# One schedule of an attention kernel against another: where the values, the alignments and the tail of the mixing stand

## The diff under test

The values are projected in the period in which their unit attends, after the second scores, and not in the one before. Keys come after the transposes of the probabilities. The alignments move from the second, third and fourth period that a round counts from zero to the first, second and third: one in each period that attends layer 0. An alignment's transposes follow the mixing on TensorE, and their copy to SBUF moves from VectorE to ScalarE. What ScalarE, GpSimd and VectorE do with a result in PSUM has a step of its own now (`natural_out`, `queries_out`, ...), with another place in the order. Banks 4 to 6 are shared in another way. In the mixing's tail a multiplication into `att` and an addition into `res` become four `scalar_tensor_tensor` for each row block, which read PSUM, scale and add; the second scores wait for `res`.

```diff
--- before.py
+++ after.py
@@ -153,9 +151,9 @@
 
 
         BANK_MIX = 2
-        BANK_NATURAL, BANK_ROW, BANK_AL_X = 4, 4, 4
-        BANK_Q, BANK_V = 5, 5
-        BANK_K, BANK_AL_SCORES = 6, 6
+        BANK_NATURAL, BANK_K, BANK_AL_X = 4, 4, 4
+        BANK_Q, BANK_AL_SCORES = 5, 5
+        BANK_V, BANK_ROW = 6, 6
         BANK_ZT, BANK_FF = 7, 7
         AL_CW = slice(D, 2 * D)
 
...
@@ -223,11 +244,15 @@
                     k = l * CHAINS + c - back
                     return unit(it + k // PER_ROUND if k < 0 or k >= PER_ROUND else it, k % PER_ROUND // CHAINS, k % CHAINS)
 
-                project, attend, feed, coming, aligned = at(0), at(1), at(2), at(-1), at(2)
+                project, attend, feed, coming = at(0), at(1), at(2), at(-1)
                 if coming is not None and coming.l > 0:
                     coming = None
-                if aligned is not None:
-                    aligned = unit(aligned.it + 1, 0, aligned.c) if aligned.l == 0 else None
+                aligned = None
+                k = l * CHAINS + c
+                if k == 1:
+                    aligned = unit(it, 0, 2)
+                elif k in (2, 3):
+                    aligned = unit(it + 1, 0, k - 2)
 
                 def step(name, u):
                     if u is not None:
@@ -236,39 +261,46 @@
                 step("align_split", aligned)
                 step("scores_0", attend)
                 step("maxes_0", attend)
-                step("natural", project)
                 step("scores_1", attend)
                 step("spread", feed)
                 step("exps_0", attend)
+                step("values", attend)
                 step("maxes_1", attend)
+                step("exps_1", attend)
+                step("natural", project)
+                step("queries", project)
                 step("center", feed)
-                step("exps_1", attend)
-                step("queries", project)
-                step("keys", project)
-                step("encode_first", coming)
                 step("norm", feed)
+                step("natural_out", project)
+                step("norm_out", feed)
+                step("values_out", attend)
                 step("turn_0", attend)
                 step("turn_1", attend)
                 step("turn_2", attend)
                 step("turn_3", attend)
                 step("norm_parts", feed)
+                step("queries_out", project)
+                step("keys", project)
                 step("row", project)
-                step("values", project)
+                step("keys_out", project)
+                step("row_out", project)
+                step("feed", feed)
+                step("feed_out", feed)
                 step("align_scores", aligned)
+                step("leak", feed)
                 step("align_probs", aligned)
-                step("feed", feed)
-                step("align_turn", aligned)
-                step("leak", feed)
                 step("encode", feed)
                 step("mix", attend)
+                step("align_turn", aligned)
                 step("align_out", aligned)
+                step("encode_first", coming)
 
             def rounds(it):
                 for l in range(LAYERS):
                     for c in range(CHAINS):
                         period(it, l, c)
 
-            for c in range(CHAINS):
+            for c in range(2):
                 first = unit(0, 0, c)
                 for name in ("align_split", "align_scores", "align_probs", "align_turn", "align_out"):
                     do(name, first)
...
@@ -376,34 +406,28 @@
                     mm = pe.transpose(ps[0:T_CTX, BANK_AL_SCORES, s * P:(s + 1) * P], align_p[:, s, :], ident[:])
                 mm.then_inc(al_pt_mm, 1)
 
-            def behind(u):
-
-                return u.it * PER_ROUND + (u.c + CHAINS - PER_ROUND)
-
             def align_out(u):
                 pe.wait_ge(xhi_rd, u.b + 1)
                 pe.wait_ge(xlo_rd, u.b + 1)
 
                 pe.wait_ge(th_rd, u.b * DT)
-                if isinstance(u.it, int) and u.it == 0:
-                    pass
-                else:
-                    pe.wait_ge(row_rd, behind(u))
-                pe.wait_ge(al_pt_rd, u.b + 1)
+                if projected_with(u) is not None:
+                    pe.wait_ge(kraw_rd, projected_with(u) * DT)
                 for m in range(DT):
                     for k in range(DT):
                         three(bank2(BANK_AL_X)[:, m, :], wa_hi[:, k, m * P:(m + 1) * P], wa_lo[:, k, m * P:(m + 1) * P],
                               xt_hi[:, k, :], xt_lo[:, k, :], k == 0, False)
+                    if m == 0:
+                        pe.wait_ge(al_pt_rd, u.b + 1)
                     mm = pe.matmul(bank2(BANK_AL_X)[:, m, :], cw[0:T_CTX, m * P:(m + 1) * P], align_pt[0:T_CTX, :],
                                    start=False, stop=True)
                 mm.then_inc(al_x_mm, 1)
 
             def natural(u):
 
-                pe.wait_ge(row_rd, u.n)
-                if u.l == 1 or (u.l == 0 and isinstance(u.it, int) and u.it == 0):
-                    if not (isinstance(u.it, int) and u.it == ROUNDS):
-                        pe.wait_ge(th_rd, aligned_before(u) * DT)
+                pe.wait_ge(kraw_rd, u.n * DT)
+                if aligned_last(u) is not None:
+                    pe.wait_ge(th_rd, aligned_last(u) * DT)
                 if u.l == 0:
                     pe.wait_ge(x0_rd, u.b * DT + DT)
...
@@ -450,7 +465,7 @@
 
             def row(u):
 
-                pe.wait_ge(nat_rd, u.n + 1)
+                pe.wait_ge(v_rd, u.n)
                 if u.l == 0:
                     pe.wait_ge(ckeep_rd, u.b * 2 + 2)
                 else:
@@ -462,7 +477,7 @@
 
             def values(u):
 
-                pe.wait_ge(q_rd, u.n + 1)
+                pe.wait_ge(row_rd, u.n + 1)
                 a_hi, a_lo = (ct_hi, ct_lo) if u.l == 0 else (enc_hi, enc_lo)
                 for b, (t, n) in enumerate(key_blocks(u.l)):
                     out = bank2(BANK_V)[0:n, b, :]
@@ -489,7 +504,7 @@
 
             def scores_1(u):
 
-                pe.wait_ge(att_rd, u.n * ST)
+                pe.wait_ge(res_rd, u.n * ST)
                 scores(u, 1)
 
             def turn(u, j):
...
@@ -565,6 +580,11 @@
                                    bias=align_nmax[:, s:s + 1], accum_out=align_sum[:, s:s + 1]).then_inc(al_e_rd, 1)
                 act.activation(cw[0:T_CTX, :], ps[0:T_CTX, BANK_AL_SCORES, AL_CW], ACT.Copy).then_inc(cw_rd, 1)
 
+            def align_turn(u):
+                act.wait_ge(al_pt_mm, u.b + 1)
+                act.wait_ge(al_x_mm, u.b)
+                act.activation(align_pt[0:T_CTX, :], ps[0:T_CTX, BANK_AL_SCORES, 0:S], ACT.Copy).then_inc(al_pt_rd, 1)
+
             def align_out(u):
                 act.wait_ge(al_x_mm, u.b + 1)
                 act.wait_ge(x0_rd, u.b * DT)
...
@@ -796,25 +813,25 @@
                 dve.tensor_scalar(var[:, s:s + 1], mv[:, s, 1:2], D / (D - 1.0), None, ALU.mult).then_inc(var_rd, 1)
 
             def mix(u):
-                att_h = att[:].rearrange("p s (h d) -> p s h d", h=HEADS)
-
                 def mixed(s):
                     return ps[:, BANK_MIX + s, 0:HEADS * VH].rearrange("p (h d) -> p h d", h=HEADS)
 
                 for s in range(ST):
+
+                    recip = ps[:, BANK_MIX + s, HEADS * VH:HEADS * VH + HEADS]
                     dve.wait_ge(av_mm, u.n * ST + (s + 1))
-                    dve.reciprocal(rsum[:, s], mixed(s)[:, :, DH]).then_inc(rsum_rd, 1)
+                    dve.reciprocal(recip, mixed(s)[:, :, DH]).then_inc(rsum_rd, 1)
                     if s == 1:
                         stats(u, 0)
                     dve.wait_ge(rsum_rd, u.n * ST + (s + 1))
-                    dve.tensor_tensor(rscale[:, s], rsum[:, s], keep_q[u.c][:, s:s + 1].broadcast_to([P, HEADS]), ALU.mult).then_inc(rscale_rd, 1)
+                    dve.tensor_scalar(rscale[:, s], recip, keep_q[u.c][:, s:s + 1], None, ALU.mult).then_inc(rscale_rd, 1)
                     dve.wait_ge(rscale_rd, u.n * ST + (s + 1))
-                    dve.tensor_tensor(att_h[:, s], mixed(s)[:, :, 0:DH], rscale[:, s].unsqueeze(2).broadcast_to([P, HEADS, DH]),
-                                      ALU.mult).then_inc(att_rd, 1)
-                    dve.wait_ge(att_rd, u.n * ST + (s + 1))
                     if s == 1:
                         dve.wait_ge(bn_rd, u.n * ST + 1)
-                    dve.tensor_tensor(res[:, s, :], att[:, s, :], enc_n[u.c][:, s, :], ALU.add).then_inc(res_rd, 1)
+                    for h in range(HEADS):
+                        ins = dve.scalar_tensor_tensor(res[:, s, h * DH:(h + 1) * DH], mixed(s)[:, h, 0:DH], rscale[:, s, h:h + 1],
+                                                       enc_n[u.c][:, s, h * DH:(h + 1) * DH], ALU.mult, ALU.add)
+                    ins.then_inc(res_rd, 1)
 
             def spread(u):
                 dve.bn_aggr(mv[:, 0, :], bn[:, 0, :]).then_inc(mv_rd, 1)
...
```

(56 more changed lines are left out.)

## What the kernel has to compute

```python
# x: (64, 256, 256), ctx_1024: (64, 77, 256), all float32
scores = einsum('bsd,btd->bst', x, ctx_1024)
ti = einsum('bst,btd->bsd', softmax(scores), ctx_1024)
x = tanh(concatenate([x, ti], -1) @ trans_W + trans_b) + x     # the alignment

q, k, v = x, ctx_1024, ctx_1024
for i in range(3):
    Q, K, V = relu(q @ Wq[i] + bq[i]), relu(k @ Wk[i] + bk[i]), relu(v @ Wv[i] + bv[i])
    # four heads; keys whose row of k sums to zero are masked,
    # rows of the result whose row of q sums to zero are zero
    out = softmax(Qh @ Kh.T / sqrt(64)) @ Vh + q
    enc = gamma * (out - mean) / (std + 1e-8) + beta
    enc = leaky_relu(enc @ Wff[i] + bff[i], 0.2) + enc
    q, k, v = enc, enc, enc
```

## Where the time went without the edit

| what | value |
|---|---|
| time, median of 3 runs | 3247.01 us (3245.71 to 3248.08) |
| time of the profiled execution, and its span | 3248.76 us, 3247.0 us |
| mean granted clock of TensorE | 0.967 |
| busy: TensorE (PE) | 2928.9 us, 90% |
| busy: VectorE (DVE) | 2335.3 us, 72% |
| busy: ScalarE (ACT) | 1931.6 us, 59% |
| busy: GpSimd (POOL) | 1122.8 us, 35% |
| share of the chain that ended last | PE 56%, DVE 24%, issue 11%, POOL 5%, ACT 3% |
| first scores of a fat period, 8 matmuls in the timeline | 1.13 us |
| natural's 4 transposes | 0.66 us |

### Profiler output for the unedited kernel

How to read it: one execution, slowest core, us unless ns; L and a number is a source line. 1 busy time by engine, 2 the same in 40 slices (tenths; PEclk the granted TensorE clock), 3 DMA queues, 4 the chain that set the end, 5 groups by cost and what they waited for, 6 DMA issues and landing times.

```text
span 3247.0 us, 72122 instructions
## 1 busy us (share of the span) xinstructions
PE 2928.9 (90%) x23552; PEld 2667.4 (82%) x23552; DVE 2335.3 (72%) x7325; ACT 1931.6 (59%) x5825; POOL 1122.8 (35%) x1540
## 2 busy tenths in 40 slices
PE   4999898999989898999999998989999898989895
PEld 4888888888888888888888888878888888888884
DVE  3777777777777777777777777777777777777773
ACT  2656565656656565666666565656566565656652
POOL 1333333333333333333333333333333333333321
PEclk8999999999999999999999999999999999999997
DMA  2000000000000000000000000000000000000000
GB/s 76 7 27 2 27 2 27 5 23 14 15 22 6 27 1 27 5 23 5 23 14 15 27 2 27 2 27 5 23 14 15 22 6 27 1 27 4 14 8 7
DMA packets 62567, 53.25 MB, mean 16 GB/s; under 512 B 20450, under 2 KB 62114, under 8 KB 62116
## 3 DMA queue, kind: packets, MB, share of 16 engines
q1 hardware_dynamic: 62116, 47.69, 4.9%
HBM read 30.89 MB, written 16.78 MB: 15 GB/s over the span
## 4 chain that ended last, share of the span: by engine, by line
PE 56%; DVE 24%; issue 11%; POOL 5%; ACT 3%; DMA 0%; DVEq 0%; SPq 0%; POOLq 0%; ACTq 0%
PE ps L515 13%; PE ps L499 8%; PE ps L343 8%; PE ps L345 6%; PE ps L344 6%; DVE nmax L782 5%; PE ps L525 4%; PE ps L480 4%; DVE bn L792 2%; DVE z L835 2%; DVE ln_hi L841 2%; PE ps L368 2%; DVE rscale L810 2%; DVE att L812 2%; DVE ln_lo L844 1%
## 5 line engine op out<-in xcount | busy, mean ns | idle before, releaser
L625 ACT ACTIVATE prob<-ps,nmax 128x256 f32<-128x256 f32 (+1 forms) x1536 | 526.1, 429 | 194.8 <-DVE nmax L782 193.5
L782 DVE TENSOR_REDUCE nmax<-ps 128x2 f32<-128x512 f32 (+1 forms) x768 | 399.4, 560 | 97.3 <-PE ps L480 67.6
L788 DVE COPY prob_t<-ps 128x512 f32<-128x512 f32 (+1 forms) x384 | 231.0, 601 | 209.5 <-PE ps L499 208.5
L689 POOL TENSOR_TENSOR std<-var,half 128x2 f32<-128x2 f32 x192 | 134.5, 700 | 608.6 <-DVE var L796 608.6
L499 PE MATMUL ps<-ident,prob 128*128 128x128 f32 (+1 forms) x2560 | 313.2, 274 | 3.7 <-ACT prob L625 3.7
L499 PEld LDWEIGHTS ps<-ident,prob 128*128 128x128 f32 (+1 forms) x2560 | 288.2, 143 | 4.5 <-ACT prob L625 4.5
L849 DVE SCALAR_TENSOR_TENSOR ff<-ff 128x256 f32<-128x256 f32 x384 | 145.3, 419 | 200.3 <-ACT ff L645 200.3
L343 PE MATMUL ps<-ln_hi,w_hi 128*128 128x256 f32 x768 | 230.1, 300 | 55.3 <-DVE ln_lo L844 55.3
L525 PE MATMUL ps<-ident,z 128*128 128x128 f32 x768 | 133.4, 297 | 102.4 <-DVE z L835 101.9
L638 ACT ACTIVATE ln_t<-ps,cols 128x256 f32<-128x256 f32 x384 | 204.0, 610 | 28.3 <-PE ps L525 28.2
L345 PE MATMUL ps<-ln_hi,w_lo 128*128 128x256 f32 x768 | 217.3, 283 | 0.0
(11 more groups left out here) (247 smaller groups left out, 9087.3 us busy)
## 6 DMA issues: line engine op xcount, KB each, us to landing
out_t<-final SPq DMA_DIRECT2D x64, 256.0 KB, 2.6
xt_a<-in_x_t SPq DMA_DIRECT2D x22, 256.0 KB
xt_b<-in_x_t SPq DMA_DIRECT2D x21, 256.0 KB
xt_c<-in_x_t SPq DMA_DIRECT2D x21, 256.0 KB
prob_t<-in_w_qkvf SPq DMA_DIRECT2D x6, 512.0 KB, 4.2
ct_a<-in_ctx_t SPq DMA_DIRECT2D x22, 77.0 KB
cn_a<-in_ctx_n SPq DMA_DIRECT2D x22, 77.0 KB
ct_b<-in_ctx_t SPq DMA_DIRECT2D x21, 77.0 KB
```

What stands on the lines that cost most here:

```text
L625: act.activation(prob[:, s, j, 0:n], bank2(2 * s + j // 2)[:, j % 2, 0:n], ACT.Exp, bias=nmax[:, s, j:j + 1]).then_inc(p_rd, 1)
L782: dve.tensor_reduce(nmax[:, s, 2 * pair:2 * pair + 2], bank2(2 * s + pair)[:, :, 0:n], AX.X, ALU.max, negate=True).then_inc(max_rd, 1)
L788: dve.tensor_copy(prob_t[0:n, j, 0:nb, :], bank2(j)[0:n, 0:nb, :]).then_inc(ptd_rd, 1)
```

## A guess before measuring

TensorE was taken to bound the kernel, busy for nine tenths of the span. From 3247 us, minus 150 for waits, minus 25 for the clock, plus 65 for new waits gave 3137 us, range 3065 to 3215 us.

## Measured

Change in run time: -2.8%.

The changed kernel takes 3157.03 us (3154.88 to 3159.04, 4 runs) against 3247.55 us (3245.71 to 3251.55, 4 runs) for the kernel before: ratio 0.9719, with an interval of 0.9704 to 0.9734. That is 90.5 us less. The profiled execution took 3158.18 us, with a span of 3156.4 us and a mean granted clock of 0.972.

A forecast was written before the change was run, and what follows sets the result against it.

The forecast's parts named there:

- 85 us net out of TensorE's waits: TensorE's waits for z, ln_lo and att: minus 150 us; new waits before the second scores in fat periods: plus 65 us.
- Idle time sits in the thin periods, and an alignment in each of them covers it: Periods attending layer 0: about 13 us of the 152 us round is idle; alignment matmuls after mixing cover the second scores' wait.
- The waits for z, ln_lo and att fall by three quarters, 150 us: TensorE's waits, 198.7 us in total: about three quarters were expected to go, minus 150 us.
- Values and natural make TensorE's stretch ahead of the wait for z longer by nearly a microsecond: TensorE between scores and the wait for z: values and natural's transposes now stand there, lengthening it by nearly a microsecond.
- A steadier TensorE falls to the lower clock less often, 25 us: TensorE's clock, 0.98 granted in the round: steadier work was to mean less time at the lower clock, minus 25 us.
- Against it stands a new wait ahead of the second scores, 0.5 us in each of the six fat periods, 65 us in all: Second scores wait for the sum, not the product, without natural's transposes ahead: some 0.5 us per fat period, plus 65 us.
- The danger named: Mixing's tail on VectorE: 350 ns per fused piece, not about 220, eats the gain: about 3265 us; slower by over 0.2%: 0.10.

## Looking back

### Why the prediction of 3137 us held, and which of its steps did not

The forecast was 3137 us, in a range of 3065 to 3215 us; the kernel takes 3157.03 us, down from 3247.55 us. Direction and size came out, the account behind them only in part, and the number owes something to luck. The forecast took 85 us net out of TensorE's waits and 25 us out of the lower clock. Measured, those waits fell by 21.4 us net, and 62.9 us came from TensorE's busy time, of which the clock explains some 19 us.

(Below, "natural" is the step that transposes a unit's input into rows; att is the scaled result of the mixing and res its sum with the input; z is the normed result and ln_lo the low part of its transpose. Thin periods are the three that attend layer 0, fat ones the other six.)

**The main cause is the new order of the steps, with the banks that go with it.** With the order alone, the alignments in their old places and the tail of the mixing as it was, the kernel took 3126.4 us, 121.0 us below the kernel before. Of the shorter span 59.1 us are busy time of TensorE, at a mean granted clock of 0.963, lower than the 0.967 before, and 63.1 us idle time. The tail in one pass takes back 30 us: the changed kernel with the old tail took 3127.4 us. The places of the alignments give nothing: with them put back it took 3157.55 us.

**"Idle time sits in the thin periods, and an alignment in each of them covers it": wrong.** The three thin periods held 5.68 of the 11.19 us that TensorE idled in the round shown, about half. The first did idle for 2.02 of its 12.11 us. But the alignment brought its own work and its own chain along: with it the period takes 17.11 us and TensorE idles for 1.48 us of it, and the two behind it idle 2.47 and 1.42 us. What the fourth period loses (20.27 to 14.45 us) the first nearly gains.

**"The waits for z, ln_lo and att fall by three quarters, 150 us": the direction held, the size did not.** They were 198.7 us, and z and ln_lo still cost 107.2 us after, so that 91.5 us went. What is left for z, 68.8 us, lies in the thin periods alone, where the alignments were to cover it.

**"Values and natural make TensorE's stretch ahead of the wait for z longer by nearly a microsecond": wrong.** The keys left that stretch when the values came. In a fat period TensorE could begin the norm's transposes 5.81 us after the first scores before, and begins them 5.85 us after them with the order alone. It is z that became earlier: its first half starts 5.73 us after the first scores before and 5.19 us with the order alone. The flags of natural no longer stand among the statistics, and the scaling of two small operands took 0.15 us in place of 0.54 us.

**What the sum left out: TensorE's busy time.** It fell by 62.9 us with the same matmuls, more than the idle time did (27.7 us). Only a part of that is the clock: with the order alone it fell by 59.1 us at a lower mean clock. Two scores with natural's transposes between them took 2.74 us from first start to the next product's; with the scores back to back and the transposes among the products they take 2.28 us. A fat period in which TensorE waits for nothing took 14.96 us before and 14.45 us after. How the 62.9 us divide among such seams was not measured.

**"A steadier TensorE falls to the lower clock less often, 25 us": near in size, but not shown to have given the time.** The mean granted clock rose from 0.967 to 0.972. The lower level is half speed, so that the lost share is 1 less the mean clock: 0.033 x 3247 = 107 us before and 0.028 x 3156 = 88 us after, an estimate of 19 us less. But the order alone ran at 0.963 and gained all the same, and what raised the clock, the new places of the alignments (0.963 to 0.972), gave no time. In the round shown, a mean below 1.00, and so some time at 1.2 GHz, comes in two periods of each kernel: in the second before (0.91) and the first after (0.90), each behind or within a thin period with gaps, and in the ninth of both (0.89), behind a gap of some 1.7 us where the loop turns. The Trainium skill, TensorE: Matmul & The Clock Gate, section "What's actually happening", says that the engine runs at 1.2 GHz when it has been idle and at 2.4 GHz when kept busy. The trace agrees in so far as the clock fell behind gaps and stood at 1.00 in the fat periods without them; but not every gap brought it down, as the second period after, with 2.47 us of idle time, stood at 1.00.

**"Against it stands a new wait ahead of the second scores, 0.5 us in each of the six fat periods, 65 us in all": the wait is there, the sum is near by luck.** (6 x 21 x 0.5 is 63.) It is 70.1 us for res after. But only four of the fat periods have it, 0.54 us each, 45 us in all: the fourth period stands behind an alignment and the ninth seldom waits. Another 21.0 us lie in the first thin period, 1.00 us each time. The old tail has 20.4 us of wait of its own in this order, so that 49.7 us are new. The fused pieces cost 278 ns each by the profile, not about 220, but they overlap, and four of them take 0.86 us from first start to last end, against 0.88 us for product and sum. The net price is smaller than the wait, 30 us, since the scaling is shorter, and with it the wait for z by 10.8 us. In the old order the same tail gains 25 us (3222.3 against 3247.45 us): there the transposes stand between the scores, TensorE waits 41.5 us ahead of the second ones with either tail, and the wait for z falls from 101.9 to 53.8 us. The danger named, pieces of 350 ns that add a microsecond in each period, did not come.

**The parts of the order work only together.** Put natural back alone and the order alone goes from 3126.4 to 3215.0 us; put the alignment's steps back too and it is 3296.5 us, of which up to 29.1 us are a wait for a bank that the new order shares between queries and alignment and the kernel before does not. But move natural alone in the kernel before and it takes 3273.9 us, with the alignment's steps 3280.1 us, both slower than 3247 us. The traces show one reason on ScalarE. With natural alone moved, its reading stands behind the exponentials and those of queries and keys follow, so that the norm is read 8.43 us after the first scores (7.71 us in the kernel before); with queries and keys read behind the transposes of the probabilities it is read 6.49 us after them. TensorE's wait for ln_lo is 98.4 us in the one and 38.2 us in the other. And with the transposes gone from between the scores, the old order waits 95.9 us for att (41.5 us before). The keys are projected behind the transposes as well in the full order, and the values fill TensorE in their place.

Still open is how the 154 us between natural with the alignment's steps and the full order divide among values, keys, banks and the later `encode_first`: no run moved one of these alone. What gives back the better clock of the new places is known in part. They take away 44.4 us of waits for res in the second period, and bring 25.1 us more for z, 14.9 us for a result of GpSimd that were not there, and a fifth period of 15.26 in place of 14.46 us, as it no longer stands behind an alignment.

### What to carry to other kernels

In a kernel whose engines run one fixed order, a step moved on one engine pays only if the steps behind it on the other engines move too: natural's move alone cost 27 us, and was worth 89 us in the full order. Before a wait is hung on a later result, ask what stands between it and the instruction it holds back: the same tail gained 25 us with transposes there and lost 30 us without. And filling a thin period with work evens out the periods, but shortens the sum only if it takes away more wait than it moves elsewhere: here the new places of the alignments changed nothing (3157.55 and 3157.03 us).

### What the runs showed of the hardware

Two of VectorE's small operations are held up by GpSimd. The scaling of 4 elements before, a `tensor_tensor` with both inputs in SBUF, began while GpSimd worked in 316 of its 384 cases, and all of these ended with GpSimd's instruction, to within 0.04 us, after a median of 0.33 us and at most 0.77 us; the other 68 took 0.14 to 0.16 us. One of the 316 took 0.54 us and ended at 1627.90, where GpSimd's two subtractions end (1626.29 plus 1.59 us); in the run with natural moved alone one took 0.68 us and again ended with them (1629.99 and 1629.97). The flags of 2 elements, a `tensor_scalar` in SBUF, took 0.99 us in place of about 0.17 us in the run with natural put back. It hangs on hundredths of a microsecond: with the order alone, a scaling that began 0.01 us ahead of GpSimd's second subtraction took 0.15 us. The statistics of 256 elements, with one input, took 0.40 us beside GpSimd and 0.39 us without it. The new scaling, a `tensor_scalar` that reads PSUM, takes 213 ns for each of the three chains, where the old one took 327 to 409 ns, and at most 0.22 us in the 295 cases that began while GpSimd worked. The Trainium skill, SBUF — State Buffer, section "Who interferes with whom", says that VectorE and GpSimd share a pair of ports as an exclusive lock, which a VectorE operation takes in a two-port mode, as `tensor_scalar` may enter, or with two inputs in SBUF; the trace agrees, with the ends that coincide to 0.03 us in the three cases above.

TensorE's blocks have a price at their seams, here by the starts in its timeline: natural's four transposes take 0.58 us of the row between two score blocks and 0.35 us between products, and two score blocks back to back start the next product 1.93 us after the first, against 2.16 us (1.09 and 1.07 us) when the transposes part them.
